# A fused two-layer kernel: three stretches of its schedule rearranged

### What does this kernel compute?

```python
xn = layernorm(x)
q, k, v = split(xn @ W); q, k = elu(q) + 1, elu(k) + 1          # layer 0: linear attention
s = einsum(q, einsum(k, v)) / (q . sum(k) + 1e-6)
e = argmax(xn @ gate_w.T)                                       # one of 8 experts for each token
g = (relu(xn @ wg[e]) ** 2 * (xn @ wu[e])) @ wd[e]
x = x + s * silu(g)
# layer 1: causal attention in blocks of 128 on layernorm(x), and an ffn
# that comes down to its output layernorm (ln_g, ln_b)
```

### What does the change do?

In the first layer: the broadcast load of the last row of `W` is gone; TensorE spreads that row to all partitions by a matmul with a selector, and also runs eight extra 128x128 matmuls; the first unit's q goes before the turn of the second unit; the first splits and roundings of weights are spread over the first steps; the casts of constants go one step earlier. A selector copy stands a second time before `table_rows`. At the change to the experts: the row numbers for the first loads are read into registers before the wait for the scatters, and the fourth piece of attention rows goes before the turns of the first two pairs. In the experts' stage: the preparations that stood in two blocks between rounds on VectorE are cut into ten parts that go between the operations of rounds 1, 2 and 3.

```diff
+def tile_start(eng, z, n, u):
+    return eng.value_load(z.row_i[0:1, bass.ds(n * 2 + u, 1)], min_val=0, max_val=z.E * z.REGION - P)
+
+
+def load_tile(eng, z, first, i, u):
     eng.dma_start(z.four[:, i, u, :], z.sorted_dram.ap()[bass.ds(first, P), :]).then_inc(z.loaded[u][i], 16)
...
-        row_end = z.res[:, 4 * UT:4 * UT + 3].rearrange("p t d -> p (t d)")
+        last_row = kf[:, 1].rearrange("p t d -> p (t d)")[:, 0:P]
...
         gate_ps = v_ps[:, 0, 0:KD * E].rearrange("p (k e) -> p k e", e=E)
+        row_ends = (m_ps[:, 0, 0:D], m_ps[:, 1, 0:D], v_ps[:, 1, 0:D])
...
         def load_sorted(eng, u):
 
             eng.wait_ge(g["xn_ready"], UNITS)
+            eng.wait_ge(g["tables_made"], 1)
+            starts = [tile_start(eng, z, i, u) for i in range(X_SLOTS)]
             for i in range(SLOTS):
                 eng.wait_ge(scattered[i], 16 * UT * UNITS // SLOTS)
-            eng.wait_ge(g["tables_made"], 1)
             for i in range(X_SLOTS):
-                load_tile(eng, z, i, i, u)
+                load_tile(eng, z, starts[i], i, u)
...
                     if part == 0:
-                        sp.dma_start(row_end, W[D - 1, :].partition_broadcast(P)).then_inc(g["ends_loaded"], 16)
                         sp.dma_start(gate_s[:], gate_w).then_inc(g["gate_loaded"], 16)
...
+            def spread_end(part):
+
+                pe.wait_ge(w_loaded[part], 16)
+                nc.tensor.matmul(row_ends[part], last_row, w_s[:, KD - 1, part * D:(part + 1) * D], start=True, stop=True).then_inc(g["ends_spread"], 1)
+
+            def stay_warm(count):
+                for _ in range(count):
+                    nc.tensor.matmul(k_ps[:, 0, 0:P], z.ident[:], z.ident[:], start=True, stop=True)
+
             def step(n, i, r):
+                begin = n == 0
+                if begin:
+                    stay_warm(2)
+                    spread_end(2)
+                    pe.wait_ge(g["split"], 1)
+                    q(n, i, r)
                 turn(n + 1, at(i, 1))
-                if isinstance(n, int) and n == 0:
-                    pe.wait_ge(g["split"], 1)
-                q(n, i, r)
-                if isinstance(n, int) and n == 0:
+                if not begin:
+                    q(n, i, r)
+                if begin:
                     pe.wait_ge(g["split"], 3)
                     pe.wait_ge(g["cast"], 5)
                 keys(n, i, r)
...
-            pe.wait_ge(g["consts"], 6)
+            pe.wait_ge(g["consts"], 1)
+            stay_warm(6)
+            pe.wait_ge(g["selector"], 1)
+            spread_end(0)
             pe.wait_ge(g["gate_centred"], 1)
             for k in range(KD):
                 t = nc.tensor.transpose(gate_ps[:, k], gate_c[:, k * P:(k + 1) * P], z.ident[0:E, 0:E])
             t.then_inc(g["gate_turned"], 1)
+            spread_end(1)
             run(pe, -1, step, UNITS - 1)
...
                 if begin and n == -2:
                     norm_apply(0, 0)
-                    round_weights((0, 1, 2))
+                    round_weights((0,))
                 round_turned(n + 1, at(i, 1))
+                if begin:
+                    exp_q(n, i)
+                if begin and n == -1:
+                    round_weights((1, 2))
                 if begin and n > -2:
                     norm_apply(n + 2, at(i, 2))
                 round_xn(n, i)
                 rows(value_of(n - 1))
-                exp_q(n, i)
+                if not begin:
+                    exp_q(n, i)
                 if not begin:
                     norm_apply(n + 2, at(i, 2))
                 exp_keys(n, i)
                 round_kv(n, i, r)
                 round_next(value_of(n + 1))
-                round_keys(n, i)
                 if begin and n == 0:
                     round_weights((3,))
+                round_keys(n, i)
...
             def centre_weights(part):
                 cols = w_s[:, :, part * D:(part + 1) * D]
-                dve.wait_ge(w_loaded[part], 16)
-                dve.wait_ge(g["ends_loaded"], 16)
-                m = nc.vector.tensor_tensor(cols, cols, row_end[:, part * D:(part + 1) * D].unsqueeze(1).to_broadcast([P, KD, D]), ALU.subtract)
+                dve.wait_ge(g["ends_spread"], part + 1)
+                m = nc.vector.tensor_tensor(cols, cols, row_ends[part].unsqueeze(1).to_broadcast([P, KD, D]), ALU.subtract)
                 if part < 2:
                     m.then_inc(g["part_centred"], 1)
-                    dve.wait_ge(g["consts"], 6)
                     dve.wait_ge(g["part_centred"], part + 1)
                     m = nc.vector.tensor_scalar(cols[:, KD - 1, :], cols[:, KD - 1, :], z.ident[:, P - 1:P], None, ALU.add)
...
                     centre_gate()
                     centre_weights(0)
                     centre_weights(1)
-                if begin and n == -1:
-                    split_weights((0, 1, 2))
+                    split_weights((0,))
+                if begin and n == 0:
                     centre_weights(2)
-                if begin and n == 1:
-                    sum_columns()
-                    split_weights((3,))
+                    fill_q(n, i)
                 split_keys(n - 1, at(i, -1))
                 split_kv(n - 1)
                 divisors(value_of(n - 1))
                 if there(n):
                     split_sums(n, i, r)
                 split_turned(n + 1, at(i, 1))
+                if begin and n == -1:
+                    split_weights((1, 2))
                 split_next(value_of(n))
                 norm_stats(*ahead)
                 stats_complete(*ahead)
-                fill_q(n, i)
+                if not (begin and n == 0):
+                    fill_q(n, i)
                 find_moments(*ahead)
                 negate_mean(*ahead)
                 variance_eps(*ahead)
                 fill_keys(n, i)
                 route_and_place(n, i, r)
                 keep_pick(n, i, r)
+                if n == 2:
+                    sum_columns()
+                    split_weights((3,))
...
+            dve.wait_ge(g["consts"], 1)
+            nc.vector.tensor_copy(last_row, z.ident[:, P - 1:P].to_broadcast([P, P])).then_inc(g["selector"], 1)
...
@@ -882,6 +914,8 @@
             table_owners()
             table_offsets()
             divisors(TAIL[1])
+            dve.wait_ge(g["consts"], 1)
+            nc.vector.tensor_copy(last_row, z.ident[:, P - 1:P].to_broadcast([P, P])).then_inc(g["selector"], 1)
             table_rows()
             divisors(TAIL[2])
             table_names()
...
-                if isinstance(n, int) and n == -1:
+                if isinstance(n, int) and n == -2:
...
-        value_banks = dict(zip(START, (y_banks, ht_ps, gu_ps, ht_ps, y_banks), strict=True))
+        value_banks = dict(zip(START, (y_banks, ht_ps, gu_ps, y_banks, ht_ps), strict=True))
...
-                    pe.wait_ge(g["w2_centred"], 1)
+                    pe.wait_ge(g["w2_centred"], 3)
...
-                        pe.wait_ge(z.rows_ready, z.UT * (START[4] + 1))
+                        pe.wait_ge(z.rows_ready, z.UT * (START[3] + 1))
...
-                        pe.wait_ge(z.rows_ready, z.UT * (START[3] + 1))
+                        pe.wait_ge(z.rows_ready, z.UT * (START[4] + 1))
...
                 if first:
-                    values(START[4], START[0])
+                    values(START[4], START[1])
...
-            for p, before in zip(START[:3], TAIL, strict=True):
+            for p, before in zip(START[:4], (*TAIL, START[0]), strict=True):
                 values(p, before)
             for i in range(2):
                 turn(i, i, False)
-            values(START[3], START[1])
             pe.wait_ge(z.first_sems["tables_made"], 2)
             load_owners(0)
...
-            for p in START[:3]:
+            for p in START[:4]:
                 rows(p)
             for i in range(2):
                 copy_turned(i, i, False)
-            rows(START[3])
             four_pairs(0, True, False)
...
-            def four_pairs(n, first=False, second=False, last=False):
+            def prepare(part):
+
+                if part == 0:
+                    nc.vector.tensor_tensor(shift_all[:], z.chosen[:], z.moved[:].unsqueeze(1).to_broadcast([P, z.TILES, E]), ALU.mult).then_inc(g["shifts_ready"], 1)
+                if part == 1:
+                    dve.wait_ge(g["shifts_ready"], 1)
+                    nc.vector.tensor_reduce(shift[:], shift_all[:], AX_X, ALU.add).then_inc(g["shift_found"], 1)
+                if part == 2:
+                    dve.wait_ge(g["shift_found"], 1)
+                    nc.vector.tensor_tensor(z.place[:, 0:z.TILES], z.place[:, 0:z.TILES], shift[:], ALU.subtract).then_inc(g["shift_found"], 1)
+                    nc.vector.tensor_scalar(z.last_one[:], z.ident[:], z.ident[:, P - 1:P], None, ALU.mult).then_inc(z.set_up, 1)
+                if part == 3:
+                    dve.wait_ge(g["shift_found"], 2)
```

(49 more changed lines are left out.)

### What did one profiled run look like?

How to read it: one execution, slowest core, us unless ns; L and a number is a source line. 1 busy time by engine, 2 the same in 40 slices (tenths; PEclk the granted TensorE clock), 3 DMA queues, 4 the chain that set the end, 5 groups by cost and what they waited for, 6 DMA issues and landing times.

```text
span 533.3 us, 12507 instructions
## 1 busy us (share of the span) xinstructions
PE 501.1 (94%) x3554; PEld 463.1 (87%) x3555; DVE 458.8 (86%) x1475; ACT 392.2 (74%) x891; POOL 315.6 (59%) x395
## 2 busy tenths in 40 slices
PE   1899999999999999898999999979999999999995
PEld 0899999999999999787999988868888888888894
DVE  5698999999999887568787848899999999999985
ACT  3687878787878773566777755768887888779883
POOL 4458876667676877221222027788888888776410
PEclk9999999999999999899999999999999999999999
DMA  7933222322232115656777564336656566565311
GB/s 231 236 96 115 87 93 102 84 80 80 81 81 81 50 60 191 156 160 186 207 244 228 178 191 124 99 101 134 135 121 146 119 128 131 129 141 113 70 59 60
DMA packets 59552, 68.12 MB, mean 128 GB/s; under 512 B 11880, under 2 KB 53744, under 8 KB 59504
## 3 DMA queue, kind: packets, MB, share of 16 engines
q1 hardware_dynamic: 45104, 39.73, 24.8%
q0 software_dynamic: 14400, 27.80, 21.4%
HBM read 40.25 MB, written 27.26 MB: 127 GB/s over the span
## 4 chain that ended last, share of the span: by engine, by line
PE 57%; DVE 20%; issue 8%; POOL 6%; DMA 4%; ACT 3%; DVEq 1%; SPq 0%; POOLq 0%; ACTq 0%
PE gu_ps L1083 5%; PE v_ps L1483 4%; PE q_ps L1461 3%; PE t_ps L1059 3%; DVE zg L1708 3%; PE k_ps L167 3%; PE y_ps L1102 3%; PE k_ps L168 3%; PE tq_ps L167 3%; PE k_ps L169 3%; PE m_ps L167 3%; PE tq_ps L168 3%; PE tq_ps L169 3%; PE m_ps L169 3%; PE tq_ps L394 3%
## 5 line engine op out<-in xcount | busy, mean ns | idle before, releaser
L1829 POOL DMA_INDIRECT four<-expert_rows,gather_u x64 | 70.2, 1097 | 42.3 <-DMA expert_rows<-y 22.1
L914 POOL DMA_INDIRECT sorted_rows<-xn,row_u x64 | 68.0, 1063 | 17.2 <-issue 13.7
L903 POOL TENSOR_TENSOR xn<-xn 128x512 fp32r<-128x512 f32 x32 | 43.2, 1352 | 32.2 <-ACT xn L539 31.9
L1461 PE MATMUL q_ps<-xt,wqk 128*128 128x256 f32 x256 | 60.6, 379 | 0.0
L1483 PE MATMUL v_ps<-wvo,xt 128*128 128x256 f32 x256 | 60.6, 379 | 0.0
L205 POOL DMA_DIRECT2D four<-sorted_rows x36 | 19.4, 539 | 62.6 <-issue 34.1
L1461 PEld LDWEIGHTS q_ps<-xt,wqk 128*128 128x128 f32 x256 | 48.5, 190 | 7.0 <-issue 0.4
L1598 ACT ACTIVATE xn2nd<-res,shift,rstd 128x256 f32<-128x256 f32 (+1 forms) x64 | 34.9, 593 | 23.3 <-POOL shift L1849 23.1
L1483 PEld LDWEIGHTS v_ps<-wvo,xt 128*128 128x128 f32 x256 | 46.3, 190 | 5.0
L1847 POOL TENSOR_TENSOR rstd<-var_eps,neg_half 128x4 f32<-128x4 f32 x32 | 38.6, 1207 | 15.3 <-DVE var_eps L1702 8.2
L1083 PE MATMUL gu_ps<-wgu,xgt 128*128 x288 | 40.1, 282 | 0.0
(11 more groups left out here) (253 smaller groups left out, 1772.0 us busy)
## 6 DMA issues: line engine op xcount, KB each, us to landing
expert_rows<-y SPq DMA_DIRECT2D x36, 256.0 KB, 2.8
four<-in_L_attn_x SPq DMA_DIRECT2D x32, 256.0 KB, 2.9
out_rows<-att SPq DMA_DIRECT2D x32, 256.0 KB, 2.4
res<-in_L_attn_x POOLq DMA_DIRECT2D x24, 256.0 KB, 4.4
four<-sorted_rows SPq DMA_DIRECT2D x36, 128.0 KB, 2.4
four<-sorted_rows POOLq DMA_DIRECT2D x36, 128.0 KB, 2.7
wdn<-in_L_ffn_wd SPq DMA_DIRECT2D x2, 512.0 KB, 7.2
sorted_rows<-res SPq DMA_DIRECT2D x8, 128.0 KB, 5.8
```

Source lines behind the costliest of these rows:

```text
L903: nc.gpsimd.tensor_tensor(xn2[:, s, 1], xn[:, i], xn2[:, s, 0].bitcast(F32), ALU.subtract).then_inc(g["xn_split"], 1)
L914: nc.gpsimd.indirect_dma_start(out=z.sorted_dram.ap(), out_offset=bass.IndirectOffsetOnAxis(ap=row_u[:, i // CU, k:k + 1], axis=0), in_=xn ...
L1461: m = nc.tensor.matmul(q_ps[:, j, :], wqk[:, k, j * P:(j + 1) * P], xt[:, i % 2, k, :], start=(j == 0 and k == 0), stop=(k == KD - 1), ski ...
L1829: nc.gpsimd.indirect_dma_start(out=moe[:, i % SLOTS, t, :], out_offset=None, in_=z.expert_dram.ap(), in_offset=bass.IndirectOffsetOnAxis(a ...
```

### How fast was the old version?

| | before |
|---|---|
| median of 3 runs | 533.51 us (533.1 to 534.9) |
| profiled execution | 534.9 us |
| its span in the trace | 533.3 us |
| TensorE busy (matmul) | 501.1 us, 94% |
| VectorE busy | 458.8 us, 86% |
| ScalarE busy | 392.2 us, 74% |
| GpSimd busy | 315.6 us, 59% |

### What was expected?

TensorE was taken to bound the kernel once the first layer runs, so gains at its start reach the end. 533.5 - 3.5 (start) - 3 (experts' start) - 2 (preparations) = 525.0 us, 8 times in 10 between 522.0 and 528.5.

### Faster or slower?

New time over old: 0.9877, so faster.

The changed kernel takes 527.67 us (median of 4 runs, 526.61 to 528.91) against 534.2 us before (4 runs, 533.1 to 535.67): the ratio is 0.9877, 95% interval [0.984, 0.9914]. That is 6.5 us less; the prediction was 8.5 us less, 525.0 us, with a range of 522.0 to 528.5. Against the 533.25 us that the kernel before took in 18 runs beside the experiments, the gain is 5.6 us.

What follows compares the result with a forecast made beforehand.

Steps and rivals of the forecast that it cites:

- The start: First layer: q begins at about 11 us in place of 14.9; less what later loads take back, 3.5 us gained.
- the broadcast load 1.3 us: First layer's load queue: taking 384 KB out ahead of the gate saves about 1.3 us at roughly 300 GB/s.
- the extra matmuls nothing: First layer on TensorE: the extra matmuls are short and are credited no gain.
- The experts' start: Before the first expert matmul: attention rows fill TensorE's idle time; it starts near 221.7 us, not 224.68: 3 us gained.
- the new limit: Experts' start: ScalarE scales the attention rows before copying the first turn, so the first expert matmul starts near 221.7 us.
- The preparations: Experts' rounds: of 2.9 us that TensorE lacks around VectorE's two blocks, two thirds come back: 2 us gained.
- The strongest way to slower: Ten parts (some 5 us) all exposed, start held by later loads, rows by ScalarE: 535.6 us; chance of slower 0.03.

### Why was the prediction right, and where its sum was not?

The time fell inside the range, near its slow end, and the way was right. In part that is luck: one of the three terms of the sum is not found again in the runs, and another came out right although its parts did not. The main cause of the measured gain is the start of the first layer: with that part alone the kernel took 530.09 us against 533.25 us (ratio 0.9953, interval [0.9935, 0.9971]), 3.2 us of the 5.6 us that the whole change gives against the same 533.25 us (6.5 us against the four runs beside its own). In the four traces with this start whole, the turn of the fourth unit of tokens came at 20.9 to 21.8 us in place of 25.64, 3.8 to 4.7 us earlier, and TensorE kept that to the end of the first layer.

- *The start, forecast at 3.5 us: right in size, its parts mis-sized.* The forecast gave the broadcast load 1.3 us and the extra matmuls nothing. With the broadcast put back the second part of the weights landed at 9.1 us in place of 6.1 to 7.1, and the kernel took 531.44 us, 3.8 us more than the whole change. Without the extra matmuls the fourth turn came 2.0 us later in the trace; the kernel took 528.37 us, 0.7 us more, which is within the noise. With the turn of the second unit back ahead of the first q, q began at 14.3 us in place of 10.7, and the kernel took 530.23 us, 2.6 us more; in that trace TensorE was at its lower clock before it came to the moved piece, and about 1 us of the delay is left for the order itself, an estimate. Undone one at a time the three cost 7.1 us, more than the 3.2 us that the start gives, so their prices can't be added; the traces with the broadcast and with the turn first also had a slow clock where the experts begin.
- *The clock was what the forecast missed there.* Matmuls of 256 columns at 0.21 us are TensorE's lower level, 1.2 GHz, those at 0.12 us the upper, 2.4 GHz. In the kernel before TensorE was busy for 2.3 of its first 15 us, and the first unit's q came at 0.21 us a matmul. With the extra matmuls q came at 0.12 us in five of six traces, and without them at 0.21 us; the sixth is the one with the turn first, which had idled 2.90 us ahead of the turn, so the extra matmuls help but do not ensure it. The Trainium skill, "TensorE: Matmul & The Clock Gate", Part 1: The HAM clock gate, says that the throttled state is the default and that activity releases it; the runs with and without the extra matmuls agree (0.12 and 0.21 us).
- *The experts' start, forecast at 3 us: the step that failed.* The forecast took 2.29 us of idle time, 1.90 us of turns and 2.79 us of attention rows from one trace as the price of the order, let the moved rows fill the idle time, and named ScalarE as the new limit. That price was not the order's. With the order of before and only the first layer's start changed, the same stretch, from a fixed block of attention rows to the first expert matmul, took 9.68 us in place of 12.01: 1.25 us less of waiting for the loads and 1.08 us less for the turns and rows, since the granted clock of 0.66 was not met again. The new order took 10.01 us. The rows did move into the idle time, but TensorE still waited 0.90 us for the loads, while ScalarE waited 0.24 us for the first turn and limited nothing. For the first loads went out 5.0 us after that block in place of 2.9: four row numbers are read in a row before the first issue, and they can't be read before their table is finished, at 209.7 us. In the five traces with early numbers GpSimd's first load went out 3.61 us after the table, in the three with late ones 1.7 to 2.8 us. And 0.55 us of TensorE's own issue before the first expert matmul, which the rows had covered, now stands open.
- *What this stretch is worth stays open.* The new order took 10.0 to 10.3 us in four traces (11.0 us in a fifth, where SyncE's queue was held and the clock fell), the old one 9.68 and, with the slow clock, 12.01 us in one trace each. By medians the start and the experts' start together gave 4.1 us (529.15 us with the preparations back in blocks), the start alone 3.2 us; the intervals overlap. With the start alone, two of the four executions had a mean granted clock of 0.998 and 0.999 (529.3 and 529.7 us, the trace is of the first) and two of 0.992 (530.5 and 531.5 us), so its median holds slow clocks that its trace does not. With the numbers read late again the kernel took 527.12 us, the same; there SyncE was held by another load, so that run doesn't settle what the early numbers cost the whole. Of the 3 us, between a loss of 0.3 us by the traces and a gain of 1 us by the medians is left.
- *The preparations, forecast at 2 us: right.* With only VectorE's ten preparations put back into two blocks, the four rounds around them took 41.05 us in place of 39.23, and the kernel 529.15 us, 1.5 us more. That is near the noise of whole times, but the 41 us came back in all three traces with blocks, and 39.1 to 39.2 us in four with the parts. VectorE does the same work; between TensorE's waits most of it is hidden.
- *The strongest way to slower* was ten parts that are all exposed. They were not: TensorE lacks 0.6 and 0.7 us of 10 in the two windows that hold most of them, where it had lacked 1.5 and 1.8 with the two blocks.

### What carries over to other kernels?

At the start of a kernel look for what the first long run of matmuls waits for, in each engine's own order, and move it past work of later units; take loads that only copy one row out of the queue ahead of the weights, and let TensorE spread the row. A stretch after an idle TensorE came with a slow clock in one execution and not in the next, and a wait for a load was 1.25 us longer in one than in the other: before a price from one trace is put into a sum, ask what the stretch would take at the upper level, and take a second trace. Reading numbers early helps only if what they are read from is ready early. Set-up work that must be done on a busy engine costs least in pieces of a few hundred ns between the operations that another engine awaits.

### What was not expected of the hardware?

The clock column did not show the slow start of the kernel before. The window of before that holds the slow q and k of the first unit, and two pieces of its chain there:

```profile
15.00:20.00 5.00, 5.00 (x29) 5.00 (x28) 2.43 (x8) 2.93 (x6) 2.14 (x4) 1.00 1.10 217
```

```profile
15.22 0.21 PE tq_ps L167
15.43 0.21 PE tq_ps L168
```

It reads 1.00, with matmuls 0.21 us apart up to 19 us; at 220 us the same column reads 0.66. Nor did it without the extra matmuls (1.00 from 10 to 15 us); with the broadcast back and with the turn first it did (0.73 there, and 0.76 from 15 to 20 us). The Trainium skill, "TensorE: Matmul & The Clock Gate", Seeing it yourself, says that the clock's records have been seen to be unreliable on trn2; this trace agrees, and the distance between starts is the safer reading.

The issue of one and the same 128 KB load on SyncE's queue took 0.43 us in five of the eight traces, and 0.66, 1.73 and 2.57 us in the others, which was enough to move the loads behind it.
